# A graph layer's edge spreading: x and clearing moved between DMA queues, and the running sum of ranks as eight bf16 shares

## The chip, the cores and the metric

The kernel runs on one core of one Trainium2 chip. The metric is the device time of one execution, in microseconds. Three executions of the kernel before took 2959.52, 2960.9 and 2969.81 us; the median is 2960.9 us.

## The reference

The input is x (12500 nodes, 256 channels, float32), 212500 edges (src, dst sorted, weight), and the weights of two layers.

```python
# layer 1: a graph product with a residual
h = layernorm(x) @ W                                   # 12500 x 256
agg = segment_sum(h[dst] * edge_weight[:, None], src)  # one row per edge, added up by node
x = x + agg + bias
# layer 2: a feed-forward layer for half of the nodes, chosen by a routing weight
n = layernorm(x)
weights = n @ wr + br
idx = top_k(weights, 6250)[:6249]
y = (gelu(n[idx] @ w1 + b1) @ w2 + b2) * weights[idx]
x = x + (n with y added at idx)
```

## The kernel before

**Stages.** Five blocks follow one another, each ending with all engines: `prepare` (edge lists loaded and turned, constants, the first two pairs of node tiles), `spread`, `finish`, `choose` (the top half) and `ffn`. The change touches `prepare` and `spread`.

**Tiles.** The nodes are 98 tiles of 128 rows. The residual x lies in SBUF as `base` (98 tiles of 128 x 256, 131 kB each). In `prepare` the last 32 tiles of `base` serve as scratch for the edge lists, so their x can only be loaded afterwards.

**spread.** The edges are taken in 104 steps of 2048, in four parts (k = 0 to 3) of 26 steps; a step has four groups of 512 edges. For each group:
- VectorE makes `home` (L707), a 0/1 row over the 98 destination tiles for each edge, and every second group `pick` (L713) from `rel`, the broadcast of each edge's row in the window of h;
- TensorE makes the messages (L867, `pick` times the window of h, fp32) and then, for the next group, the ranks (L849 to L853): the running sum `before_sum` of the edges already put to each tile, plus the counts inside the group. Row 4 of the bank then holds the new running sum, the same in each of the 128 partitions;
- ScalarE copies that row out as the next `before_sum` (L910, `sum_copy`) and then the messages (L929), scaled by the edge's weight;
- VectorE multiplies the ranks with `home` (L771, `found`), adds up (L774) and makes `put_row` (L779);
- GpSimd issues four indirect DMAs (L1005), each scattering 128 message rows of 1028 bytes into `space[k % 2]`, a DRAM buffer with 768 rows for each tile.

In parts 1 to 3 the engines also fetch what the part before has put (`load_rows`), and add it up (L877, L735). In part 0 they instead make h two tiles at a time (`node_sums`, `node_root`, `node_normal`, `node_turn`, `node_product`, `node_copy`, `node_store`).

Buffers `msg` and `put_row` have a slot for each of the four groups of a step. A slot is written again when its four scatters have landed (`scattered`).

**Order.** Each engine's order is written out by hand in `body(k, j, q)`, where q is the step and j its kind: in part 0, j is 0, 1, then 2 for steps 2 to 8, 9, 10, then 11 for steps 11 to 22, 23, 24, 25.

**Clearing.** Rows 416 to 639 of each tile's space are filled with zeros before scatters may reach them (`clear_space`, L336). ScalarE issues this at the end of a step of part 0: 10 tiles after each of steps 0 to 8; after step 9 the last 8 tiles and the rows of 28 extra blocks. GpSimd waits for all of it before step 10. In steps 11 to 24 the second space is cleared likewise, 8 tiles a step.

**x.** SyncE loads tiles 0 to 3 in `prepare` (L401) and 4 to 15 at the start of `spread` (L694); ScalarE loads 16 to 39 after step 0, 40 to 65 after step 1 and the last 32 after step 9 (L956, L959), always behind the clears of that step.

**SyncE** in `spread` loads, for each half step, the window of h (L659) and the broadcast of rel (L661), and in part 0 stores h (L321).

Of the kernel before, what the change touches and what calls it, by code (L numbers as in the profile page):

```python
# [5 lines left out]
P = 128  # L6
# [12 lines left out]
BATCH = 4  # L19
TG = 4  # L20
WEIGHTS = 6
CONSTS = 18
# [9 lines left out]
LISTS = 32  # L32

# [49 lines left out]
def build_constants(nc, kit):  # L83
# [22 lines left out]
    st.wait(g.memset(kit.first_row[:], 1.0))  # L106

    st.wait(g.affine_select(out=kit.first_row[:], in_=kit.first_row[:], compare_op=ALU.is_equal, fill=0.0,
                            base=0, pattern=[[0, P]], channel_multiplier=1))
    st.wait(g.tensor_copy(kit.first_row_r[:], kit.first_row[:]))  # L110
# [10 lines left out]
def build(nc, x, src, dst, wgt, W, bias, wr, br, w1, b1, w2, b2, out):  # L121
# [39 lines left out]
    with ExitStack() as whole:  # L161
# [26 lines left out]
        with ExitStack() as middle:  # L188
            kit.base = sb(middle, "base", [P, NT, D])
            with ExitStack() as edge_ctx:  # L190
# [3 lines left out]
                kit.first_row = sb(edge_ctx, "first_row", [P, P])  # L194
                kit.first_row_r = sb(edge_ctx, "first_row_r", [P, P], F32R)
# [25 lines left out]
                kit.x_loaded = [sem(f"x_loaded{i}") for i in range(6)]  # L221
# [118 lines left out]
def prepare(nc, kit):  # L340
# [8 lines left out]
    with ExitStack() as c:  # L349
# [43 lines left out]
        @block.sync  # L393
        def _(sp):
            for a, t, loaded in ((dst, dst_i, dst_loaded), (src, src_i, src_loaded), (wgt, wgt_f, wgt_loaded)):
                sp.dma_start(t[0:1, 0, :], a[0:E1].rearrange("(o e) -> o e", o=1)).then_inc(loaded, 16)
                sp.dma_start(t[0:1, 1, :], a[E1 - OVER:2 * E1 - OVER].rearrange("(o e) -> o e", o=1)).then_inc(loaded, 16)
                for q0, q1 in ((1, 8), (8, Q)):
                    sp.dma_start(t[q0:q1, :, :], a[q0 * STEP_RUNS * E1 - OVER:q1 * STEP_RUNS * E1 - OVER]
                                 .rearrange("(q g e) -> q g e", g=STEP_RUNS, e=E1)).then_inc(loaded, 16)  # L400
            sp.dma_start(base[:, 0:2 * EARLY, :], x[0:2 * EARLY * P, :].rearrange("(t p) d -> p t d", p=P)  # L401
                         ).then_inc(kit.x_loaded[0], 16)
            sp.wait_ge(consts_ready, CONSTS)
            clear_space(sp, kit, 0, NT - 1, 1, 0, 2 * P, kit.tail_cleared[0])
            clear_space(sp, kit, 0, NT - 1, 1, 2 * P, FLOOR - 2 * P, kit.tail_cleared[0])
# [113 lines left out]
def spread(nc, kit):  # L519
# [5 lines left out]
    with ExitStack() as c:  # L525
# [11 lines left out]
        before_sum = sb(c, "before_sum", [P, NT], F32R)  # L537
# [109 lines left out]
        def _(sp):  # L647
# [28 lines left out]
            def body(k, j, q):  # L676
# [3 lines left out]
                for bt in range(GROUPS_A_STEP):  # L680
                    for item in items(k, j, q, bt):
                        load_rows(k, *item)
                    if bt == 0 and not (k == 0 and j == 0):
                        load_run(k, q, 1)
                    if bt == 2 and not (j == 25 and k == PARTS - 1):
                        load_run(k if j < 25 else k + 1, q + 1, 0)
                    if k == 0 and bt % 2 == 1 and node_lives(j, q, bt, 2):
                        p, b = node_slot(j, q, bt)
                        node_store(kit, sp, p - 2, b)
# [3 lines left out]
            for i, (t0, t1) in enumerate(((2 * EARLY, 4 * EARLY), (4 * EARLY, 4 * EARLY + 8))):  # L693
                sp.dma_start(base[:, t0:t1, :], kit.x[t0 * P:t1 * P, :].rearrange("(t p) d -> p t d", p=P)  # L694
                             ).then_inc(kit.x_loaded[1 + i], 16)
# [3 lines left out]
        def _(dve):  # L699
# [40 lines left out]
            def node_parts(j, q, bt):  # L740
                if bt % 2 == 0:
# [5 lines left out]
                    if j == 9 and bt == 0:  # L747
                        dve.wait_ge(kit.x_loaded[4], 16)
                    if node_lives(j, q, bt, 0):
                        node_sums(kit, dve, p, b)  # L750
                else:
# [5 lines left out]
                    if j == 1 and bt == 3:  # L757
                        dve.wait_ge(kit.x_loaded[3], 16)
                    if j == 10 and bt == 3:
                        dve.wait_ge(kit.x_loaded[5], 32)  # L760
# [79 lines left out]
        def _(pe):  # L840
            t_ = nc.tensor

            def ranks(q, bt):
# [5 lines left out]
                t_.matmul(out[:], lhsT=kit.first_row_r[:], rhs=before_sum[:].unsqueeze(1).to_broadcast([P, BATCH + 1, NT]),  # L849
# [54 lines left out]
        def _(act):  # L904
            def sum_copy(q, bt, part=None):
                t = GROUPS_A_STEP * q + bt
                act.wait_ge(rank_done, t + 1)
                if part is not None:
                    act.activation(counts[0:1, part, :], rank_ps[bt % 2][0:1, BATCH, :], ACT.Copy).then_inc(counts_kept, 1)
                act.activation(before_sum[:], rank_ps[bt % 2][:, BATCH, :], ACT.Copy,  # L910
                               scale=(1.0 if part in (None, PARTS) else 0.0)).then_inc(sum_ready, 1)
# [21 lines left out]
            def body(k, j, q):  # L933
# [9 lines left out]
                if k == 0 and j < 9:  # L943
                    clear_space(act, kit, 0, 10 * q, 10, FLOOR, MAIN * P - FLOOR)
                if k == 0 and j == 9:
                    clear_space(act, kit, 0, 90, NT - 90, FLOOR, MAIN * P - FLOOR)
# [6 lines left out]
                if k == 0 and j in (0, 1, 9):  # L953
                    n = {0: 0, 1: 1, 9: 2}[j]
                    t0, t1 = ((16, 40), (40, NT - LISTS), (NT - LISTS, NT - 1))[n]
                    act.dma_start(base[:, t0:t1, :], kit.x[t0 * P:t1 * P, :].rearrange("(t p) d -> p t d", p=P)  # L956
                                  ).then_inc(kit.x_loaded[3 + n], 16)
                    if n == 2:
                        act.dma_start(base[0:kit.LAST, NT - 1, :], kit.x[N - kit.LAST:N, :]).then_inc(kit.x_loaded[5], 16)  # L959
# [21 lines left out]
            act.activation(before_sum[:], kit.row[:, 0:NT], ACT.Copy, scale=0.0).then_inc(sum_ready, 1)  # L981
# [5 lines left out]
        def _(pool):  # L987
            def body(k, j, q):
                if j == 0 and k < 2:
                    pool.wait_ge(kit.tail_cleared[k], 32)  # L990
                if k == 0 and j == 10:
                    pool.wait_ge(kit.space_cleared[0], 16 * 11)
                if j == 0 and k > 0:
                    pool.wait_ge(kit.space_cleared[k % 2], 16 * {1: 14, 2: 12, 3: 15}[k])
# [833 lines left out]
```

## Time and profile before

| | |
|---|---|
| profiled execution | 2965.41 us |
| its span (first to last instruction) | 2963.5 us |
| granted TensorE clock, mean | 0.944 |
| PE busy | 2514.8 us (85%) |
| DVE busy | 1893.3 us (64%) |
| ACT busy | 1054.9 us (36%) |
| POOL busy | 1900.0 us (64%) |
| POOL, scatters of L1005 | 1664, 971 ns each |
| DMA | 705.15 MB, 238 GB/s over the span |

PE is TensorE's matmuls, DVE VectorE, ACT ScalarE, POOL GpSimd; a q behind a name (ACTq, SPq) is the engine's sequencer, which issues the DMAs. Shares are over the whole span, so they are means over stages with different limits. "Idle before" is the time an engine stood still just before an instruction, with what it is thought to have waited for behind the arrow; "issue" is idle time for which the profile shows no other engine's work.

### The profile page before, as it was taken

The numbers are of one execution on the slowest core, as the hardware profiler recorded it, in microseconds if no ns is written. First come the engines' busy times: TensorE is split into PE (matmuls) and PEld (weight loads), VectorE is DVE, ScalarE is ACT, GpSimd is POOL, SyncE is SP. The second block draws the span as 40 slices with busy tenths as digits, with TensorE's granted clock in tenths as the row PEclk, the third lists the DMA queues.
The fourth block names the chain that finished last, engine by engine and source line by source line (L and its number), as shares of the span: only waits on it lengthen the run. The fifth ranks groups of instructions, "written<-read, shape, count | busy, mean of one in ns | idle before, by whom it ended". The sixth has DMA issues, their size and how long they took to land. (4 is left out here: it accounts for less than half of the span.)

```text
span 2963.5 us, 50997 instructions
## 1 busy us (share of the span) xinstructions
PE 2514.8 (85%) x12659; PEld 2043.0 (69%) x12659; DVE 1893.3 (64%) x4128; ACT 1054.9 (36%) x3300; POOL 1900.0 (64%) x1848
## 2 busy tenths in 40 slices
PE   4677477767899999899999989999997699539997
PEld 3455355555788778688877767888776588429996
DVE  4455366555677666576766656777665599866664
ACT  3455255544333334333333333333333022122221
POOL 1566377677677767777777777777777155542443
PEclk8899799989999999999999999999999899759999
DMA  4988878799999999699999868999996799721222
GB/s 118 290 240 247 217 240 253 236 245 250 282 281 293 279 276 288 214 294 286 277 283 279 265 218 272 294 286 279 278 270 210 246 353 352 279 96 30 42 45 37
DMA packets 313254, 705.15 MB, mean 238 GB/s; under 512 B 45211, under 2 KB 158508, under 8 KB 312858
## 3 DMA queue, kind: packets, MB, share of 16 engines
q1 hardware_dynamic: 159624, 384.69, 45.5%
q0 software_dynamic: 89264, 231.89, 23.1%
q10 hardware_dynamic: 64279, 87.56, 10.3%
q8 instruction: 36, 0.59, 0.1%
q14 instruction: 51, 0.42, 0.0%
HBM read 378.97 MB, written 325.00 MB: 238 GB/s over the span
## 5 line engine op out<-in xcount | busy, mean ns | idle before, releaser
L1005 POOL DMA_INDIRECT space<-msg,put_row x1664 | 1615.2, 971 | 676.7 <-issue 420.4
L867 PE MATMUL msg_ps<-window,pick 128*128 128x256 f32 x3328 | 818.1, 390 | 142.1 <-ACT msg L929 128.9
L867 PEld LDWEIGHTS msg_ps<-window,pick 128*128 128x128 f32 x3328 | 638.0, 194 | 260.3 <-ACT msg L929 137.2
L877 PE MATMUL agg_ps<-held_rows,hot 128*128 128x256 f32 x2940 | 710.8, 388 | 29.1 <-DVE base L735 29.0
L929 ACT ACTIVATE msg<-msg_ps,cur 128x256 f32<-128x256 f32 x1664 | 648.9, 476 | 1.2 <-PE msg_ps L867 1.0
L877 PEld LDWEIGHTS agg_ps<-held_rows,hot 128*128 128x128 f32 x2940 | 538.5, 191 | 99.4 <-DVE base L735 24.2
L910 ACT ACTIVATE before_sum<-rank_ps 128x98 fp32r<-128x98 f32 x416 | 104.5, 251 | 1025.0 <-PE rank_ps L853 985.3
L771 DVE TENSOR_TENSOR found<-rank_ps,home 128x392 f32<-128x392 f32 x416 | 233.7, 562 | 280.8 <-ACT before_sum L910 279.9
L713 DVE TENSOR_TENSOR pick<-rel,known_ps 128x1024 f32<-128x1024 bf16 x208 | 252.7, 1215 | 145.0 <-DMA rel<-rel_rows 140.0
L779 DVE SCALAR_TENSOR_TENSOR put_row<-edges,rank 128x4 int32<-128x4 f32 x416 | 67.8, 163 | 324.0 <-DMA space<-msg,put_row 303.7
L707 DVE TENSOR_TENSOR home<-edges,known_ps 128x392 bf16<-128x392 f32 x416 | 232.0, 558 | 30.5 <-issue 14.2
L725 DVE TENSOR_TENSOR hot<-held_rows,known_ps 128x640 f32<-128x640 f32 x294 | 239.1, 813 | 17.0 <-DMA held_rows<-space 16.2
L849 PE MATMUL rank_ps<-before_sum,first_row_r 128*128 128x490 f32 x416 | 242.4, 583 | 7.3 <-DVE home L707 7.3
L853 PE MATMUL rank_ps<-home,ones_bf 128*128 128x392 bf16 (+3 forms) x1664 | 246.8, 270 | 0.0
L774 DVE TENSOR_REDUCE rank<-found 128x4 f32<-128x392 f32 x416 | 231.6, 557 | 7.1
L853 PEld LDWEIGHTS rank_ps<-home,ones_bf 128*128 128x128 bf16 x1664 | 164.8, 99 | 70.3 <-issue 1.4
L311 PE MATMUL agg_ps<-held_rows 128*128 128x256 f32 x376 | 111.3, 447 | 101.1 <-ACT held_rows L283 101.1
L1153 PE MATMUL last_agg_ps<-held_rows,last_hot 128*128 128x256 f32 x700 | 162.2, 389 | 34.9 <-DVE last_hot L1337 34.8
L1644 POOL DMA_INDIRECT out<-base,to_row x49 | 78.8, 1609 | 162.0 <-DVE base L1707 150.7
L1153 PEld LDWEIGHTS last_agg_ps<-held_rows,last_hot 128*128 128x128 f32 x700 | 134.2, 194 | 61.1 <-DVE last_hot L1337 41.9
L311 PEld LDWEIGHTS agg_ps<-held_rows 128*128 128x128 f32 x376 | 77.8, 218 | 120.8 <-ACT held_rows L283 109.8
L1210 POOL TENSOR_TENSOR junk<-xn,wr_sb 128x1024 f32<-128x1024 f32 (+1 forms) x25 | 57.8, 2312 | 152.8 <-DVE wts L1272 96.8
(199 smaller groups left out, 2519.7 us busy)
## 6 DMA issues: line engine op xcount, KB each, us to landing
held_rows<-space SPq DMA_DIRECT2D x360, 642.5 KB, 6.7
rel<-rel_rows SPq DMA_DIRECT2D x208, 256.0 KB
window<-h_rows SPq DMA_DIRECT2D x208, 128.0 KB
space<-msg,put_row POOLq DMA_INDIRECT x1664
space<-zero ACTq DMA_DIRECT2D x13, 1799.0 KB, 10.9
more_rows<-space SPq DMA_DIRECT2D x32, 642.5 KB, 6.4
space<-zero ACTq DMA_DIRECT2D x9, 2248.8 KB, 13.7
space<-zero ACTq DMA_DIRECT2D x4, 3598.0 KB, 45.0
```

The source lines that it names most:

```text
L707: vec.tensor_tensor(home[:, bt % 2, :, :], own.unsqueeze(2).to_broadcast([P, BATCH, NT]), row_known.unsqueeze(1).to_broadcast([P, BATCH, N ...
L713: vec.tensor_tensor(pick[:, g, :], rel[:, g, :], col_known.to_broadcast([P, RUN_EDGES]), ALU.is_equal).then_inc(pick_ready, 1)
L725: vec.tensor_tensor(hot[:, ring % 2, :, :] if main else extra_hot[:], tags.unsqueeze(2).to_broadcast([P, m, P]), tag_known.unsqueeze(1).to ...
L771: multiplied = st.mark(vec.tensor_tensor(found[:], rank_ps[bt % 2][:, 0:BATCH, :], home[:, bt % 2, :, :], ALU.mult))
L774: summed = st.mark(vec.tensor_reduce(rank[:], found[:], op=ALU.add, axis=AX.X))
L849: t_.matmul(out[:], lhsT=kit.first_row_r[:], rhs=before_sum[:].unsqueeze(1).to_broadcast([P, BATCH + 1, NT]), start=True, stop=False, skip ...
L853: last = t_.matmul(out[:, i + 1:BATCH + 1, :], lhsT=kit.ones_b[:], rhs=own[:, i:i + 1, :].to_broadcast([P, BATCH - i, NT]), start=False, s ...
L867: last = t_.matmul(msg_ps[half][:, i, :], lhsT=pick[:, g, e0:e0 + P], rhs=window[:, g, :], start=True, stop=True)
L877: last = t_.matmul(agg_ps[ring % 2][:, 0, :], lhsT=hot[:, ring % 2, m, :], rhs=data[:, m, 0:D], start=(m == 0), stop=(m == MAIN - 1))
L929: last = act.activation(msg[:, bt, kk, 0:D], msg_ps[half][:, i, :], ACT.Copy, scale=cur[:, g, WGT, k0 + kk:k0 + kk + 1])
L1005: pool.indirect_dma_start(out=space[k % 2], out_offset=bass.IndirectOffsetOnAxis(ap=put_row[:, bt, kk:kk + 1], axis=0), in_=msg[:, bt, kk, ...
L1153: last = t_.matmul(agg_ps[i % RING][:, 0 if n < NT else m, :], lhsT=hot[:, i % RING, m, :], rhs=data[:, m, 0:D], start=(m == 0 or n >= NT) ...
```

## The change

In `prepare`, SyncE issues the x of tiles 4 to 65 and two clears of 15 tiles each (tiles 0 to 29 of the first space), behind its wait for the constants and ahead of the two small clears of the last tile. ScalarE then clears 7 tiles instead of 10 after each of steps 0 to 8 (tiles 30 to 92) and 5 instead of 8 after step 9, and loads no x. The x of the last 32 tiles comes from SyncE: three tiles in step 1, four in each of steps 2 to 8, the last (partly filled) one in step 9. GpSimd waits for 13 clears instead of 11 before step 10.

The ranks' first product took row 0 of `before_sum` through a matrix that was one in row 0 and zero elsewhere, in fp32r. Now `before_sum` is bf16. Its rows 0 to 7 hold the running sum plus 1280 plus a shift of -3.5 to 3.5, rounded to bf16, which between 1024 and 2048 keeps multiples of 8; row 8 holds 1280. The stationary matrix `share` takes an eighth of each of the rows 0 to 7 and subtracts row 8, so that the roundings cancel. Scale and bias of the sum copy are then operands in SBUF, one value for each partition, instead of immediates.

```diff
+CLEARED = 30
+SHARES = 8
+SHARE_BASE = 1280.0
 ...
-    st.wait(g.memset(kit.first_row[:], 1.0))
-
-    st.wait(g.affine_select(out=kit.first_row[:], in_=kit.first_row[:], compare_op=ALU.is_equal, fill=0.0,
-                            base=0, pattern=[[0, P]], channel_multiplier=1))
-    st.wait(g.tensor_copy(kit.first_row_r[:], kit.first_row[:]))
+    for tile, first, second in ((kit.share_f, 1.0 / SHARES, -1.0), (kit.share_scale, 1.0, 0.0)):
+        st.wait(g.memset(tile[:], 0.0))
+        st.wait(g.affine_select(out=tile[:], in_=tile[:], compare_op=ALU.is_gt, fill=first,
+                                base=1 - SHARES, pattern=[[0, tile.shape[1]]], channel_multiplier=1))
+        st.wait(g.affine_select(out=tile[:], in_=tile[:], compare_op=ALU.not_equal, fill=second,
+                                base=-SHARES, pattern=[[0, tile.shape[1]]], channel_multiplier=1))
+    st.wait(g.tensor_copy(kit.share[:], kit.share_f[:]))
+    st.wait(g.tensor_scalar(kit.share_bias[:], kit.col[:], SHARE_BASE - (SHARES - 1) / 2, None, ALU.add))
+    st.wait(g.affine_select(out=kit.share_bias[:], in_=kit.share_bias[:], compare_op=ALU.not_equal, fill=SHARE_BASE,
+                            base=-SHARES, pattern=[[0, 1]], channel_multiplier=1))
 ...
 # prepare, SyncE
             sp.wait_ge(consts_ready, CONSTS)
+            for i, (t0, t1) in enumerate(((2 * EARLY, 16), (16, NT - LISTS))):
+                sp.dma_start(base[:, t0:t1, :], x[t0 * P:t1 * P, :].rearrange("(t p) d -> p t d", p=P)
+                             ).then_inc(kit.x_loaded[1 + i], 16)
+            for h in range(0, CLEARED, 15):
+                clear_space(sp, kit, 0, h, 15, FLOOR, MAIN * P - FLOOR)
             clear_space(sp, kit, 0, NT - 1, 1, 0, 2 * P, kit.tail_cleared[0])
             clear_space(sp, kit, 0, NT - 1, 1, 2 * P, FLOOR - 2 * P, kit.tail_cleared[0])
 ...
 # spread, SyncE, after the loads of bt 2
+                    if k == 0 and j == 1 and bt == 3:
+                        sp.dma_start(base[:, NT - 4:NT - 1, :], tile_rows(kit.x, NT - 4, 3, P)).then_inc(kit.x_step, 16)
+                    if k == 0 and j == 2 and bt == 3:
+                        sp.wait_ge(kit.x_step, 16 * (q - 1))
+                        hold(kit, sp)
+                        sp.dma_start(base[:, bass.ds(4 * q + (NT - LISTS - 8), 4), :],
+                                     tile_rows(kit.x, 4 * q + (NT - LISTS - 8), 4, P)).then_inc(kit.x_step, 16)
+                    if k == 0 and j == 9 and bt == 3:
+                        sp.dma_start(base[0:kit.LAST, NT - 1, :], kit.x[N - kit.LAST:N, :]).then_inc(kit.x_rest, 16)
 ...
             load_run(0, 0, 0)
             load_run(0, 0, 1)
-            for i, (t0, t1) in enumerate(((2 * EARLY, 4 * EARLY), (4 * EARLY, 4 * EARLY + 8))):
-                sp.dma_start(base[:, t0:t1, :], kit.x[t0 * P:t1 * P, :].rearrange("(t p) d -> p t d", p=P)
-                             ).then_inc(kit.x_loaded[1 + i], 16)
 ...
 # TensorE
-                t_.matmul(out[:], lhsT=kit.first_row_r[:], rhs=before_sum[:].unsqueeze(1).to_broadcast([P, BATCH + 1, NT]),
+                t_.matmul(out[:], lhsT=kit.share[:], rhs=before_sum[:].unsqueeze(1).to_broadcast([P, BATCH + 1, NT]),
 ...
 # ScalarE
-                act.activation(before_sum[:], rank_ps[bt % 2][:, BATCH, :], ACT.Copy,
-                               scale=(1.0 if part in (None, PARTS) else 0.0)).then_inc(sum_ready, 1)
+                act.activation(before_sum[:], rank_ps[bt % 2][:, BATCH, :], ACT.Identity, bias=kit.share_bias[:],
+                               scale=(kit.share_scale[:] if part in (None, PARTS) else 0.0)).then_inc(sum_ready, 1)
 ...
                 if k == 0 and j < 9:
-                    clear_space(act, kit, 0, 10 * q, 10, FLOOR, MAIN * P - FLOOR)
+                    clear_space(act, kit, 0, 7 * q + CLEARED, 7, FLOOR, MAIN * P - FLOOR)
                 if k == 0 and j == 9:
-                    clear_space(act, kit, 0, 90, NT - 90, FLOOR, MAIN * P - FLOOR)
+                    clear_space(act, kit, 0, 63 + CLEARED, NT - 63 - CLEARED, FLOOR, MAIN * P - FLOOR)
                     clear_space(act, kit, 0, kit.extra0[0], EXTRA, MAIN * P, P)
 ...
-                if k == 0 and j in (0, 1, 9):
-                    n = {0: 0, 1: 1, 9: 2}[j]
-                    t0, t1 = ((16, 40), (40, NT - LISTS), (NT - LISTS, NT - 1))[n]
-                    act.dma_start(base[:, t0:t1, :], kit.x[t0 * P:t1 * P, :].rearrange("(t p) d -> p t d", p=P)
-                                  ).then_inc(kit.x_loaded[3 + n], 16)
-                    if n == 2:
-                        act.dma_start(base[0:kit.LAST, NT - 1, :], kit.x[N - kit.LAST:N, :]).then_inc(kit.x_loaded[5], 16)
 ...
 # GpSimd
                 if k == 0 and j == 10:
-                    pool.wait_ge(kit.space_cleared[0], 16 * 11)
+                    pool.wait_ge(kit.space_cleared[0], 16 * 13)
```

VectorE's waits for x follow: one in step 0, one in step 1, and one for the rest at the end of step 10.

## Rows read from the trace of the kernel before

**Rows 1.** GpSimd in order of time: start us, us, operation [idle before].
```profile
1400.09 0.97 POOL L1005 DMA_INDIRECT space<-msg,put_row  x1 [0.30 <-issue]
1401.36 0.97 POOL L1005 DMA_INDIRECT space<-msg,put_row  x1 [0.30 <-issue]
```

**Rows 2.** TensorE in order of time, a little later in the same stretch.
```profile
1404.74 0.58 PE L849 MATMUL rank_ps<-before_sum,first_row_r 128*128 128x490 f32 x1
1405.17 0.34 PE L851 MATMUL rank_ps<-home,before 128*128 128x392 bf16 x1
1405.34 0.59 PE L853 MATMUL rank_ps<-home,ones_bf 128*128 128x392 bf16 x4
...
1409.54 0.58 PE L849 MATMUL rank_ps<-before_sum,first_row_r 128*128 128x490 f32 x1
```

**Rows 3.** GpSimd in order of time: first scatters of steps 0, 3, 10, 26, and the last.
```profile
64.49 1.21 POOL L1005 DMA_INDIRECT space<-msg,put_row  x1 [57.48 <-ACT msg L929]
...
145.31 0.97 POOL L1005 DMA_INDIRECT space<-msg,put_row  x1 [2.54 <-ACT msg L929]
...
344.61 0.97 POOL L1005 DMA_INDIRECT space<-msg,put_row  x1 [34.88 <-ACT msg L929]
...
688.99 0.97 POOL L1005 DMA_INDIRECT space<-msg,put_row  x1 [0.30 <-issue]
...
2297.94 0.97 POOL L1005 DMA_INDIRECT space<-msg,put_row  x1 [0.30 <-issue]
```

**Rows 4.** ScalarE and its DMA issues in order of time, part 0.
```profile
307.16 1.02 ACTq L336 DMA_DIRECT2D space<-zero  x2
308.21 15.95 ACTq L956 DMA_DIRECT2D base<-in_x  x1
...
342.63 0.25 ACT L910 ACTIVATE before_sum<-rank_ps 128x98 fp32r<-128x98 f32 x1 [34.01 <-issue]
...
401.79 0.35 ACTq L336 DMA_DIRECT2D space<-zero  x1
...
618.91 0.32 ACTq L336 DMA_DIRECT2D space<-zero  x1
```

**Rows 5.** VectorE in order of time: the first pick, and one of step 6.
```profile
55.66 1.22 DVE L713 TENSOR_TENSOR pick<-rel,known_ps 128x1024 f32<-128x1024 bf16 x1 [0.61 <-DMA rel<-rel_rows]
...
228.50 1.22 DVE L713 TENSOR_TENSOR pick<-rel,known_ps 128x1024 f32<-128x1024 bf16 x1 [2.94 <-DMA rel<-rel_rows]
```

**Rows 6.** Groups by shape, whole span: busy us, mean ns | idle before us.
```profile
L929 ACT ACTIVATE msg<-msg_ps,cur 128x256 f32<-128x256 f32 x1664 | 648.9, 476 | 1.2 <-PE msg_ps L867 1.0 <-issue 0.2
...
L910 ACT ACTIVATE before_sum<-rank_ps 128x98 fp32r<-128x98 f32 x416 | 104.5, 251 | 1025.0 <-PE rank_ps L853 985.3 <-issue 39.7
...
L274 ACT ACTIVATE held_rows<-base,shift,std 128x256 f32 x76 | 41.0, 590 | 0.0
```

**Rows 7.** SyncE's waits up to 60 us, and its load of x in prepare.
```profile
SPq L349 <- PEq L349: 41.5, 1, 41.5
...
L401 SPq DMA_DIRECT2D base<-in_x x1: 438/438/438, 5.4 to 5.4; - x1
...
DMA to landing us min/median/max: 14.2/14.2/14.2
```

**Rows 8.** By stretch: us, busy (x) of PE, PEld, DVE, ACT, POOL; clock, DMA share, GB/s.
```profile
5.00:15.00 10.00, 0.00 (x0) 0.00 (x0) 5.42 (x3) 0.00 (x0) 1.75 (x8) 1.00 1.02 246
80.00:85.00 5.00, 3.53 (x19) 2.56 (x18) 4.17 (x10) 3.04 (x12) 3.89 (x4) 1.00 1.02 296
325.00:330.00 5.00, 0.00 (x0) 0.00 (x0) 0.00 (x0) 0.00 (x0) 0.00 (x0) 0.50 1.12 145
336.00:344.00 8.00, 0.24 (x1) 0.24 (x2) 1.08 (x2) 1.37 (x6) 0.00 (x0) 0.50 1.08 347
```

**Rows 9.** The two clears that ScalarE issues after step 9: time to landing.
```profile
DMA to landing us min/median/max: 10.9/20.4/29.9
```

More of the change, by code:

```diff
@@ L21 @@
 WEIGHTS = 6
-CONSTS = 18
+CONSTS = 24
 NFIELD = 4
@@ L193, in build @@
                 kit.zero = sb(edge_ctx, "zero", [P, 2 * kit.ROWLEN])
-                kit.first_row = sb(edge_ctx, "first_row", [P, P])
-                kit.first_row_r = sb(edge_ctx, "first_row_r", [P, P], F32R)
+                kit.share_f = sb(edge_ctx, "share_f", [P, P])
+                kit.share = sb(edge_ctx, "share", [P, P], BF16)
+                kit.share_scale = sb(edge_ctx, "share_scale", [P, 1])
+                kit.share_bias = sb(edge_ctx, "share_bias", [P, 1])
                 kit.limit = sb(edge_ctx, "limit", [1, PARTS, NT])
@@ L220, in build @@
                 kit.h_stored = [sem(f"h_stored{i}") for i in range(2)]
-                kit.x_loaded = [sem(f"x_loaded{i}") for i in range(6)]
+                kit.x_loaded = [sem(f"x_loaded{i}") for i in range(3)]
+                kit.x_step = sem("x_step")
+                kit.x_rest = sem("x_rest")
                 kit.last_cleared = sem("last_tile_cleared")
@@ L536, in spread @@
         rank = sb(c, "rank0", [P, BATCH])
-        before_sum = sb(c, "before_sum", [P, NT], F32R)
+        before_sum = sb(c, "before_sum", [P, NT], BF16)
         counts = sb(c, "counts", [1, PARTS + 1, NT])
@@ L746, in node_parts @@
                         dve.wait_ge(kit.x_loaded[2], 16)
-                    if j == 9 and bt == 0:
-                        dve.wait_ge(kit.x_loaded[4], 16)
                     if node_lives(j, q, bt, 0):
@@ L756, in node_parts @@
                         add_bias(p - 1)
-                    if j == 1 and bt == 3:
-                        dve.wait_ge(kit.x_loaded[3], 16)
                     if j == 10 and bt == 3:
-                        dve.wait_ge(kit.x_loaded[5], 32)
+                        dve.wait_ge(kit.x_step, 16 * 8)
+                        dve.wait_ge(kit.x_rest, 16)
             def add_bias(p):
@@ L979, in node_parts @@
                         node_normal(kit, act, p, b)
-            act.activation(before_sum[:], kit.row[:, 0:NT], ACT.Copy, scale=0.0).then_inc(sum_ready, 1)
+            act.activation(before_sum[:], kit.row[:, 0:NT], ACT.Identity, bias=kit.share_bias[:], scale=0.0).then_inc(sum_ready, 1)
             act.activation(cur[:, 0, :, :], edges[:, 0, 0, :, :], ACT.Copy).then_inc(cur_ready, 1)
@@ L991, in body @@
                 if k == 0 and j == 10:
-                    pool.wait_ge(kit.space_cleared[0], 16 * 11)
+                    pool.wait_ge(kit.space_cleared[0], 16 * 13)
                 if j == 0 and k > 0:
-                    pool.wait_ge(kit.space_cleared[k % 2], 16 * {1: 14, 2: 12, 3: 15}[k])
+                    pool.wait_ge(kit.space_cleared[k % 2], 16 * {1: 14, 2: 14, 3: 15}[k])
                 if j == 0 and k >= 2:
```

## The prediction

> **What bounds the kernel now.** I read the costliest groups first, then GpSimd's scatters in order of time, then the same stretch on TensorE, then ScalarE's and SyncE's DMA issues and the DMA rate by stretch.
>
> The spread stage is 104 steps of four groups of 512 edges, each group four scatters on GpSimd, 1664 in all. In the middle of the stage two scatters start 1.27 us apart, 0.97 busy and 0.30 between them [rows 1], so a group costs 5.10 us and a step 20.4 us, and no other engine can make it less. TensorE repeats its group every 4.80 us there, from 1404.74 to 1409.54 [rows 2], 0.3 us less than GpSimd needs. The pace holds nearly everywhere from part 1 on: from the scatter at 688.99 (the first of step 26) to the last one at 2297.94 plus its 1.27 us are 1610.2 us, and 78 steps at 20.4 are 1591.2 [rows 3]. Only 19 us are lost there. Part 0 (steps 0 to 25) takes 688.99 - 64.49 = 624.5 us against 530.4, so 94 us are lost there, and this is where an edit can earn anything [rows 3]. They are lost in three places:
> - steps 0 to 2: 64.49 to 145.31, 80.8 us where the floor is 61.2;
> - steps 3 to 9: 145.31 to 310.03 (344.61 less the 34.88 waited, plus the usual 0.30), 164.7 us where the floor is 142.8;
> - between steps 9 and 10: a gap to 344.61, 34.6 us [rows 3].
> The rest, some 18 us, lies in the other steps.
>
> The gap is ScalarE's: at 308.21 its queue issues 31 tiles of x behind two clears, that issue alone holds the engine 15.95 us, and the next sum copy starts at 342.63 after 34.01 us of "issue" [rows 4]. Steps 3 to 9, each but the last behind a clear of 10 tiles, take 23.5 us (164.7/7); steps 13 to 22, behind clears of 8 tiles, take 21.7 (401.79 to 618.91, ten steps) [rows 4]. What is late in the slower ones is the broadcast of rel: at 228.50 VectorE had waited 2.94 us for it [rows 5].
>
> **The change, part by part.**
>
> **The ranks' product.** The fp32r product streams 490 columns in 0.43 us (1404.74 to 1405.17), the bf16 one beside it 392 in 0.17 (1405.17 to 1405.34) [rows 2]; as bf16, 490 take 0.17 x 490/392 = 0.21 us, so TensorE saves 0.22 us a group, 91 us over 416 groups. From part 1 on GpSimd covers all of it: a group of 4.6 instead of 4.8 us still waits for one of 5.10. In part 0 the next group's chain runs through the product, so there it can be worth up to 104 x 0.22 = 23 us. But the sum copy that follows on ScalarE changes from immediates (251 ns) to two operands read from a tile, bias and scale. The nearest rows are the message copy with one such operand, 476 ns, and the normalisation with two, 590 ns, both of 256 columns [rows 6]: 114 ns for one more, 228 for two, at most 104 x 0.23 = 24 us in part 0 with no gain beside it. The copy stands in the same chain as the product (product, sum copy, then VectorE's `found` and ScalarE's message copies behind it), so the two cancel. I take 0, and keep -23 and +24. In later parts one sum copy and four message copies are 0.25 + 4 x 0.48 = 2.2 us of 5.1, and cover it.
>
> The Trainium skill, "ScalarE: Activation LUTs", section "What ACT_TABLE_LOAD costs", says that each operand read from a [128,1] tile adds some 93 ns to an ACTIVATE and that neighbours overlap; that speaks against this edit. The rows agree in sign and roughly in size (114 ns). By the page's figure the copy would grow by an estimated 0.19 us, and the pair would come out 0.03 us a group ahead, 3 us in part 0.
>
> **The constants.** Three GpSimd instructions go and nine come before SyncE's wait in the first block; they are small and a micro or two in all. That block ends for SyncE only after 41.5 us of waiting for the others [rows 7], which covers them. Without cover: 2 us.
>
> **x and the first clears on SyncE's queue.** In the first block SyncE now issues tiles 4 to 65 of x (62 x 131 kB = 8.13 MB) and clears 30 tiles (30 x 224 rows x 1028 B = 6.91 MB) ahead of the two small clears (0.43 MB). Issuing them will hold SyncE, as it held ScalarE at 308.21, but inside its 41.5 idle us. With the rel list and the first h rows of ScalarE's queue (0.95 MB) that is 16.4 MB. The queue's last present load lands at 5.4 + 14.2 = 19.6 us [rows 7]. x alone ran at 347 GB/s, a clear with little beside it at 296 [rows 8]: 8.13/0.347 + 8.27/0.296 = 23.4 + 27.9 = 51.3 us, so the queue is empty at 71. The first window and rel of the spread stage are issued on SyncE's queue behind all this. Now `pick` starts at 55.66, 0.61 us after it could [rows 5]; then it starts at 71 + 0.384/0.296 = 72.4, 16.8 us later, and the first scatter moves from 64.49 to 81.3. What was free, idle DMA time before the spread stage, covers only part of it. At 347 GB/s for all, the first scatter is at 77; at the 246 GB/s of the loads at the start [rows 8], at some 97.
>
> The Trainium skill, "DMA: Bandwidth & Descriptors", section "Queues, rings and completion order", says that SP and ACT each own one ring on each of the same 16 engines, and that descriptors of a ring are consumed in order. That is the rule that speaks against the edit: by it a small load cannot overtake the clears; were it not so, `pick` would be only a few us late and the change would give some 12 us more. No row here decides it; a load behind that much on its own queue does not occur in the trace.
>
> In return steps 0 to 2 lose their 24 and 26 tiles of x and 3 of 10 tiles of clear each. I give them 21.3 us each, a little under the 21.7 of steps 13 to 22: 81.3 + 63.9 = 145.2, as before (145.31). The start earns nothing.
>
> **Steps 3 to 9.** The clear falls from 10 tiles (2.30 MB) to 7 (1.61), and steps 2 to 8 get 4 tiles of x (0.52 MB) from SyncE, issued behind the load of rel, with a wait for the x of the step before; behind it on the queue stand the h store and the next loads, but that x is a step (20 us) old, so it costs nothing. The sum of 2.13 MB lies between the 8 and the 10 tile steps: (2.13 - 1.84)/(2.30 - 1.84) of the way from 21.7 to 23.5 is 22.8; as less of it is clears, nearer 22. I take 22.4: seven steps 156.8 us instead of 164.7, to 302.0. Bounds 20.4 and 23.5 a step.
>
> **Between steps 9 and 10.** The 31 tiles are gone from ScalarE's queue, so its stall goes. Next comes GpSimd's own wait for all clears before step 10 (13 of them now). The two clears issued at 307.2 landed 10.9 and 29.9 us later [rows 9], that is at 337.4, and the second ran at 145 GB/s with nothing beside it [rows 8]: it is slow by itself and stays (28 extra blocks). Only the first shrinks, from 8 tiles to 5: 0.69/0.296 = 2.3 us. The new issue comes at 302.0 - 2.9 = 299.1, the landing 27.9 later at 327.0, the scatter at about 327.5 instead of 344.61: 17.1 us earlier, of which the stage before gave 8. So of the 34.6 us only some 9 are earned. After that four groups lie ready for GpSimd, 1 us more. The later waits (14 clears for part 2) count the same DMAs and are met early.
>
> **Sum.** 0 + 0 + 0 + 8 + 9 + 1 = 18 us. The profiled execution took 2965.4 us (span 2963.5); the median of the three runs is 2960.9. 2965.4 - 18 = 2947.4 in a profile, 2943 as a median.
>
> **The rivals.**
> (a) More comes back: the first scatter at 77 and steps 0 to 9 at the floor, 281; clears issued 2.9 earlier, landing 27.9 later, 306.5; 38 us less, 2 more in the later steps: 2921. For it: the wait seen inside such a step is the one for rel [rows 5], and it may go as a whole. Against: the clears and x still come, and steps 13 to 22 with less to move were not at the floor.
> (b) The start costs more: 16.4 MB at 246 GB/s take 66.7 us, first scatter 97, 15.4 later than in my sum: 2958.
> (c) Slower: the clears in one piece drop to the 145 GB/s that the extra blocks showed and x to 246: 7.34/0.145 = 50.6 instead of 24.8, and 33.0 instead of 23.4, 35.4 us more: 2978. It decides once the first scatter is later than about 114. Against: those extra blocks are 1028 B pieces, these clears 2056 B, and 8 tiles of them landed in 10.9 us [rows 9].
> (d) The rank edit costs what the sum copy adds and gives nothing: +20 to 24 us in part 0: 2965. Against: product and copy are in one chain.
>
> **Chances.** My case 0.45 (own range 2933 to 2956), (a) 0.15, (b) 0.18, (c) 0.10, (d) 0.12. The bound of 0.5% is 14.8 us, so faster means under 2946.1: 0.29 of my case and (a), 0.44; same 0.44; slower (c) and a little of (d), 0.12. Range 2918 to 2970.
>
> **What would show it.** Right: first scatter near 81 with a `pick` that waited some 15 us or more for rel; ScalarE's longest "issue" idle gone; a wait of some 25 us of GpSimd before step 10; step 10 near 327; sum copy at 440 to 480 ns; product near 370 ns; later parts still 1.27 us a scatter. Wrong: a first scatter near 65 or beyond 95, a step 10 before 310, scatters of later parts not at 1.27, or a TensorE clock that falls in the later parts, where I count on the present one.

## The result, and the profile after

The changed kernel took 2935.5 us as the median of four runs (2928.52 to 2935.85), against 2962.75 us for the kernel before on the same chip (2959.52 to 2969.81): a ratio of 0.9903, 95% interval 0.9887 to 0.9918, and 27.3 us less between the two medians. Forecast were 2943 us and 18 us. By the forecast's own bound of 0.5% that is faster, which it had given a chance of 0.44. The profiled execution has a span of 2933.9 us where it was 2963.5, at the same granted clock (0.943 and 0.944).

GpSimd's scatters in order of time, the rows that answer to [rows 3] (start us, us, operation, idle before):

```profile
85.28 1.24 POOL L1018 DMA_INDIRECT space<-msg,put_row  x1 [76.32 <-ACT msg L949]
...
148.80 0.96 POOL L1018 DMA_INDIRECT space<-msg,put_row  x1 [0.30 <-issue]
...
327.29 0.96 POOL L1018 DMA_INDIRECT space<-msg,put_row  x1 [25.34 <-DMA space<-zero]
...
673.09 0.96 POOL L1018 DMA_INDIRECT space<-msg,put_row  x1 [0.87 <-ACT msg L949]
...
2274.35 0.96 POOL L1018 DMA_INDIRECT space<-msg,put_row  x1 [0.30 <-issue]
```

The rows are the first scatters of steps 0, 3, 10 and 26, and the last one; they hold most of the account. Steps 3 to 9 end at 327.29 - 25.34 + 0.30 = 302.25.

| stretch | before, us | after, us | earned | forecast |
|---|---|---|---|---|
| start of the program to step 3 | 145.3 | 148.8 | -3.5 | 0 |
| steps 3 to 9 | 164.7 | 153.5 | 11.2 | 8 |
| gap ahead of step 10 | 34.6 | 25.0 | 9.6 | 9 |
| steps 10 to 25 | 344.4 | 345.8 | -1.4 | 1 |
| parts 1 to 3, to the last scatter's end | 1610.2 | 1602.5 | 7.7 | 0 |
| all that follows | 664.3 | 658.3 | 6.0 | 0 |

The lines add up to the 29.6 us between the two profiled executions. The last line is not shown to be an effect of the change: over all the kernels profiled below that stretch takes between 656 and 665 us, and those with and without the change overlap. Single profiles scatter by some us in the other lines too: on one chip, kernels with the same clears, x and scatters differed by up to 9 us in the line of parts 1 to 3 (e5 and e7 below).

SyncE's queue at the start, and VectorE's first pick behind it, which answer to [rows 5, 7]:

```profile
8.99 9.88 SPq L417 DMA_DIRECT2D base<-in_x  x2
18.92 46.99 SPq L348 DMA_DIRECT2D space<-zero  x4
67.54 0.39 SPq L676 DMA_DIRECT2D window<-h_rows  x1
67.98 1.27 SPq L678 DMA_DIRECT2D rel<-rel_rows  x1
```

```profile
76.28 1.22 DVE L736 TENSOR_TENSOR pick<-rel,known_ps 128x1024 f32<-128x1024 bf16 x1 [4.62 <-DMA rel<-rel_rows]
```

SyncE was busy issuing until 65.9: the two rows at 8.99 and 18.92 together cover 57 us, although nothing in them waits on a semaphore. Its first load of the spread stage went out at 67.54, and VectorE then stood idle only 4.62 us for it. VectorE's waits between 50 and 300 us say the same; its longest single one is for the end of the first block:

```profile
DVE known_ps L837 <- PEq L361: 30.2, 1, 30.2
DVE pick L736 <- DMA rel<-rel_rows: 16.2, 8, 4.6
```

What the DMA engines did meanwhile, by stretch (columns as in [rows 8]):

```profile
20.00:45.00 25.00, 13.48 (x81) 12.04 (x82) 7.49 (x20) 13.09 (x27) 0.00 (x0) 0.86 1.10 355
45.00:70.00 25.00, 2.88 (x12) 1.72 (x12) 2.88 (x7) 1.09 (x3) 0.00 (x0) 0.59 0.89 287
```

The DMA engines carried 355 and 287 GB/s there. That is 16.1 MB in 50 us, close to the estimate's 16.4 MB in 51.

The clears after step 9, in time to landing [rows 9]: the small one 7.0, the extra blocks 29.5 us, as before.

```profile
DMA to landing us min/median/max: 7.0/18.3/29.5
```

TensorE in a stretch of a later part, to be read beside [rows 2]; the first line is from the kernel before and stands there just ahead of its product at 1404.74, the others are from the changed kernel:

```profile
1403.20 1.89 PE L867 MATMUL msg_ps<-window,pick 128*128 128x256 f32 x8
```

```profile
1402.06 1.89 PE L887 MATMUL msg_ps<-window,pick 128*128 128x256 f32 x8
1403.79 0.37 PE L869 MATMUL rank_ps<-before_sum,share 128*128 128x490 bf16 x1
1404.00 0.33 PE L871 MATMUL rank_ps<-home,before 128*128 128x392 bf16 x1
...
1408.54 0.37 PE L869 MATMUL rank_ps<-before_sum,share 128*128 128x490 bf16 x1
```

The groups of the scatters and of the sum copy in the changed kernel, beside [rows 6]:

```profile
L1018 POOL DMA_INDIRECT space<-msg,put_row x1664 | 1599.1, 961 | 667.2 <-issue 420.1 <-ACT msg L949 182.4 <-DVE put_row L799 39.3
...
L930 ACT ACTIVATE before_sum<-rank_ps,share_bias,share_scale 128x98 bf16<-128x98 f32 x412 | 178.2, 432 | 957.1 <-PE rank_ps L873 951.6 <-issue 5.6
```

The matmul behind the product now starts 0.21 us after it (1403.79 to 1404.00), as forecast. But the product itself starts 1.73 us after the message products (1402.06 to 1403.79), where it started 1.54 us after them (1403.20 to 1404.74), so nearly all of that is given back: from one product to the next are 4.75 us where there were 4.80. This is not TensorE waiting for a slower engine. Between 900 and 1860 us the commonest distance is 4.79 in the kernel before and in e1, e6 and e7 below, which have an fp32r product, and 4.76 in the changed kernel and in e2, whatever the copy. The bf16 product is worth some 0.03 us a group, not 0.22. The copy takes 432 ns, a little under the 440 to 480 expected. By the Trainium skill, "ScalarE: Activation LUTs", section "What ACT_TABLE_LOAD costs", the copy would have grown by two times 93 ns; it grew by 181, and the trace agrees with the page better than with the 228 ns that I took from the nearest rows. The row that nothing in the forecast asked for is that of the scatters: one now takes 961 ns where it took 971, and those 10 ns are paid 1664 times by the engine that sets the pace.

### The profile page after: what moved, and what is told of

It is laid out like the page before. It is cut to its first block and busy times, and to the rows that moved or that the text cites. A ratio compares the mean times of both kernels' runs of the same rounds, so it can differ in the third digit from the quotient of the medians.

```text
span 2933.9 us, 51042 instructions
## 1 busy us (share of the span) xinstructions
PE 2496.6 (85%) x12659; PEld 2035.9 (69%) x12659; DVE 1895.3 (65%) x4128; ACT 1126.3 (38%) x3300; POOL 1885.8 (64%) x1854
## 5 line engine op out<-in xcount | busy, mean ns | idle before, releaser
L1018 POOL DMA_INDIRECT space<-msg,put_row x1664 | 1599.1, 961 | 667.2 <-issue 420.1
L930 ACT ACTIVATE before_sum<-rank_ps,share_bias,share_scale 128x98 bf16<-128x98 f32 x412 | 178.2, 432 | 957.1 <-PE rank_ps L873 951.6
L748 DVE TENSOR_TENSOR hot<-held_rows,known_ps 128x640 f32<-128x640 f32 x294 | 239.2, 814 | 20.8 <-DMA held_rows<-space 19.4
L869 PE MATMUL rank_ps<-before_sum,share 128*128 128x490 bf16 x416 | 155.1, 373 | 22.1 <-DVE home L730 22.1
L1808 ACT ACTIVATE act_out<-up_ps,b_sb 128x512 f32<-128x512 f32 (+1 forms) x104 | 69.1, 665 | 222.3 <-PE up_ps L1769 222.3
```

Source lines behind the costliest of these rows:

```text
L748: vec.tensor_tensor(hot[:, ring % 2, :, :] if main else extra_hot[:], tags.unsqueeze(2).to_broadcast([P, m, P]), tag_known.unsqueeze(1).to ...
L1018: pool.indirect_dma_start(out=space[k % 2], out_offset=bass.IndirectOffsetOnAxis(ap=put_row[:, bt, kk:kk + 1], axis=0), in_=msg[:, bt, kk, ...
```

## The experiments

In the runs below the kernel before took some 2940 us instead of 2963. So each kernel is read by its ratio to the kernel before beside it. e1 to e4, e9 to e11 and the changed kernel again ran on one chip, e5 to e8 on another; marks in time are read within a chip where a few us matter. "Step n" is the start of its first scatter. e10 is the kernel before in all but a 64 byte shift and takes the same time, so its trace stands in for it on the first of these chips.

**e1: the moves alone.** The changed kernel with the product, the sum copy, their constants and tiles of the kernel before.

```diff
-                t_.matmul(out[:], lhsT=kit.share[:], ...
+                t_.matmul(out[:], lhsT=kit.first_row_r[:], ...
-    ... ACT.Identity, bias=kit.share_bias[:], scale=(kit.share_scale[:] if ... else 0.0))
+    ... ACT.Copy, scale=(1.0 if part in (None, PARTS) else 0.0))
```

> The kernel before with the moves of x and clears alone; ranks, sum copy and SBUF tiles as before. Theory M (the moves earn some 15 to 18 us in part 0, and the faster scatters, 961 ns instead of 971, come with the ranks' edit): scatters at 971 ns, first scatter near 85, step 10 near 328, step 26 near 673, total some 15 to 17 us less than before (about 2946). Rival (the scatter's pace comes with the moves, or with the chip of the day): scatters at 961, total near 2935.

Measured: ratio 0.9936 (0.9912 to 0.9960), 18.8 us less; scatters 973 ns; step 0 at 83.97, step 10 at 320.50, step 26 at 657.02. The moves earn about what they were forecast to earn; the interval spans 12 to 26 us. Against e10, step 3 comes 4.6 us later (147.16 for 142.53), steps 3 to 9 are 14.6 us shorter and the gap 9.8.

**e2: the ranks alone.** The kernel before with the shares, and x and clears where they were.

```diff
-                kit.first_row_r = sb(edge_ctx, "first_row_r", [P, P], F32R)
+                kit.share = sb(edge_ctx, "share", [P, P], BF16)
...
-                t_.matmul(out[:], lhsT=kit.first_row_r[:], ...
+                t_.matmul(out[:], lhsT=kit.share[:], ...
```

> The kernel before with the ranks' product in shares alone; x and clears as before. Theory M: part 0 as before within 3 us (first scatter 64.5, step 10 near 344, step 26 near 689), scatters at 961 ns, so 10 ns x 1664 = 16 us at most and some 12 to 13 us less in all (about 2949). Rival (d) of the prediction: the longer sum copy costs 20 us in part 0. Rival: no change at all (2961), the pace belongs to something else.

Measured: ratio 0.9963 (0.9949 to 0.9978), 11 us less; scatters 962 ns; step 0 at 65.61, step 10 at 339.37, step 26 at 679.61. Part 0 takes 614.0 us, in e10 611.9; parts 1 to 3 take 1590.8 us, in e10 1607.8. So part 0 earns nothing, and what is earned lies in the later parts. The two halves add up to the whole within their intervals: 0.64% and 0.37% against 0.97%.

**e5: six more small instructions on GpSimd.** Is it the place of the scatter loop's code?

```diff
+    for _ in range(6):
+        st.wait(g.memset(kit.eps[:], EPS))
     st.wait(g.memset(kit.first_row[:], 1.0))
```

> The kernel before with six more small fills of eps among GpSimd's constants and nothing else. Open is why the scatters take 961 to 962 ns in kernels with the ranks' edit and 971 to 973 ns without it; the tiles' addresses are out. Theory C (where the scatter loop's code lies, which six more instructions ahead of it move): scatters at 961 ns, total some 12 us less than the kernel before. Theory P (the fp32r product): 971 ns and no change in the total.

Measured: ratio 1.0001 (0.9988 to 1.0013), scatters 971 ns. Six more instructions ahead do not give the faster scatter. That does not rule out the place of code altogether: this edit did change another indirect DMA of GpSimd, the gather of `xn_rows` in a later stage. The two rows are of the kernel before and of e5:

```profile
L1634 POOL DMA_INDIRECT base<-xn_rows,from_row x49 | 49.3, 1006 | 21.5 <-issue 14.3 <-DVE from_row L1672 7.2
```

```profile
L1636 POOL DMA_INDIRECT base<-xn_rows,from_row x49 | 50.2, 1024 | 21.6 <-issue 14.3 <-DVE from_row L1674 7.3
```

**e6: the ranks' edit with an fp32r product.** The lines are against e2.

```diff
-                kit.share = sb(edge_ctx, "share", [P, P], BF16)
+                kit.share = sb(edge_ctx, "share", [P, P], F32R)
...
-        before_sum = sb(c, "before_sum", [P, NT], BF16)
+        before_sum = sb(c, "before_sum", [P, NT], F32R)
```

> The kernel before with the ranks' edit in fp32r: shares, constants and the sum copy's two tile operands as in the edit, but the share matrix and before_sum are fp32r, so TensorE's product is as long as before (583 ns). Theory P (the product's stream or its reads slow the scatters): scatters at 971 ns, total some 12 us above the kernel with the edit in bf16. Theory C (code): 961 ns. Rival (d) of the prediction: product long and copy long together cost up to 20 us in part 0 (step 26 at 700 instead of 680); if product and copy are in one chain, as predicted, step 26 comes 10 to 20 us later than with bf16.

Measured: ratio 0.9978 (0.9961 to 0.9994); scatters 960 ns with the product at 581 ns and the copy at 432. So the scatter's time does not go by the product. Part 0 takes 679.81 - 63.99 = 615.8 us, against 614.0 with the bf16 product in e2 (another chip): the 10 to 20 us that I expected from a longer chain did not come. A product worth 0.03 us a group could give part 0 some 3 us at most.

**e7: the sum copy alone.**

```diff
-                act.activation(before_sum[:], rank_ps[bt % 2][:, BATCH, :], ACT.Copy,
-                               scale=(1.0 if part in (None, PARTS) else 0.0)).then_inc(sum_ready, 1)
+                act.activation(before_sum[:], rank_ps[bt % 2][:, BATCH, :], ACT.Identity, bias=kit.zero[:, 0:1],
+                               scale=(kit.ones[:, 0:1] if part in (None, PARTS) else 0.0)).then_inc(sum_ready, 1)
```

> The kernel before, the sum copy alone changed: Identity with a bias (zero) and a scale (one) read from tiles; product and constants as before. Copy at 430 ns instead of 251. By the prediction's chain it costs part 0 up to 0.18 us x 104 = 19 us (step 26 near 705 against 689) and nothing later. Rival: off the chain, within 4 us of the kernel before.

Measured: ratio 1.0003 (0.9991 to 1.0016), scatters 971 ns, the copy at 433; step 26 at 677.00, part 0 takes 612.7 us, less than in e5 on the same chip (618.1). No cost of the copy's 0.18 us shows, in part 0 either, where the forecast had up to 19 us. With e6 it follows that product and copy do not cancel in one chain, as I had argued: the copy costs nothing that these runs can see, and the product hardly gives anything.

**e3 and e9: the addresses.** The changed kernel with unused tiles that push `put_row` and `msg` back.

```diff
                 kit.share_bias = sb(edge_ctx, "share_bias", [P, 1])
+                sb(edge_ctx, "pad0", [P, 48])     # e3: [P, 62]
...
         before_sum = sb(c, "before_sum", [P, NT], BF16)
+        sb(c, "pad1", [P, 96], BF16)              # e3: [P, NT]
```

> The changed kernel with two unused tiles (248 and 196 bytes a partition) that put msg, put_row and all that lies behind them back at the SBUF addresses of the kernel before. If the scatter's 961 ns come from where msg and put_row lie, this one has 971 ns and takes some 13 us more than the changed kernel (about 2948). If they come from the bf16 product, the sum copy or the program's code, it has 961 ns and takes as long as the changed kernel (2935).

> The changed kernel with two unused tiles of 192 bytes a partition, so that edges, before_sum, put_row and msg lie exactly at the addresses of the kernel before (198720 for put_row, 198784 for msg); e3 had missed them by 96 bytes. Theory A (the scatter's 961 or 971 ns go by where put_row and msg lie): 971 ns, and some 12 us more than the changed kernel beside it. Rival R (they go by something else that the ranks' edit brings): 961 ns, no difference.

Measured: e3 ratio 0.9916 (0.9894 to 0.9939), scatters 960 ns, but its tiles had missed the old places by 96 bytes. e9, with all of them exactly there: ratio 0.9913 (0.9899 to 0.9927), scatters 959 ns.

**e10: the addresses, from the other side.** The kernel before, its tiles at the addresses of e6.

```diff
+                sb(edge_ctx, "pad0", [P, 16])
                 kit.limit = sb(edge_ctx, "limit", [1, PARTS, NT])
```

> The kernel before with one unused tile of 64 bytes a partition ahead of limit, which puts put_row and msg at the addresses they had in e6 (198784 and 198848), where the scatters took 960 ns. Theory A: 960 ns and some 12 us less than the kernel before, with nothing else changed. Rival R: 971 ns, no difference.

Measured: ratio 1.0000 (0.9985 to 1.0016), scatters 974 ns. Addresses are out, both ways. The groups of the scatters (busy us, mean ns | idle before) of e9 and then of e10, on one chip:

```profile
L1020 POOL DMA_INDIRECT space<-msg,put_row x1664 | 1596.6, 959 | 653.4 <-issue 430.6 <-ACT msg L951 169.1 <-DVE put_row L801 29.6
```

```profile
L1006 POOL DMA_INDIRECT space<-msg,put_row x1664 | 1620.3, 974 | 657.3 <-issue 429.8 <-ACT msg L930 198.2 <-DVE put_row L780 29.3
```

Over all profiles: with the edit's nine constants 959 to 962 ns (the changed kernel twice, e2, e3, e4, e6, e8, e9, e11), without them 971 to 974 (before, e1, e5, e7, e10). On the two chips of the experiments parts 1 to 3 take 1590 to 1595 us in the eight kernels of the first kind and 1600 to 1608 in the four of the second; 10 ns for each of their 1248 scatters are 12.5 us. The first pair, 1602.5 and 1610.2 us, shows only part of it.

By itself none of these makes the difference: the product's length (e6), the copy's operands (e7), six more instructions (e5), the addresses (e9, e10). What the nine instructions leave in SBUF is not the likely cause either, for an instruction that runs ahead of them splits the kernels in the same way: GpSimd's first `iota`, which fills `row` at 3.1 us, the first of the nine only at 4.64. The kernel before, then the changed one (busy us, mean ns | idle before):

```profile
L99 POOL IOTA row<- 128x128 f32 x1 | 0.2, 237 | 0.1
```

```profile
L102 POOL IOTA row<- 128x128 f32 x1 | 0.2, 243 | 0.1
```

It takes 237 or 238 ns in the five kernels without the nine instructions and 242 or 243 in the nine profiles with them, while the memset of `zero` just behind it takes 527 or 528 in all. That points to something about the program as a whole, such as which instructions it holds for GpSimd and where their code lies. One of the nine is a `tensor_scalar`, which GpSimd otherwise first runs after the scatters. None of this was tried, and why a scatter changes by 10 ns stays open.

**e4: the extra blocks cleared early.** The gap ahead of step 10 was forecast to be the landing of those 28 blocks.

```diff
+                if k == 0 and j == 1:
+                    clear_space(act, kit, 0, kit.extra0[0], EXTRA, MAIN * P, P)
                 if k == 0 and j == 9:
                     clear_space(act, kit, 0, 63 + CLEARED, NT - 63 - CLEARED, FLOOR, MAIN * P - FLOOR)
-                    clear_space(act, kit, 0, kit.extra0[0], EXTRA, MAIN * P, P)
```

> The changed kernel with the clear of the 28 extra blocks issued by ScalarE after step 1 instead of step 9; the same bytes. Theory (that clear's own 30 us hold GpSimd before step 10): the wait before step 10 falls from 25 to some 5 us, that of the clear of 5 tiles, steps 2 and 3 lose 3 to 8 us to the moved clear, total 12 to 17 us less than the changed kernel (about 2920). Rival (it hampers the start as much as it held step 10, since its writes are slow wherever they stand): total within 4 us of the changed kernel.

Measured: ratio 0.9862 (0.9838 to 0.9887). GpSimd's wait ahead of step 10:

```profile
311.29 0.95 POOL L1019 DMA_INDIRECT space<-msg,put_row  x1 [2.56 <-DMA space<-zero]
```

25 us have become 2.56. Steps 0 to 9 with the gap take 224.2 us (87.09 to 311.29), on the same chip 239.2 in the changed kernel run again: 15.0 less, the moved clear's own cost included (step 2 takes 26.99 us). But step 0 came 4.1 us later than there, with nothing changed ahead of it, so step 10 came 10.9 us earlier. In the total 0.29% are left, some 9 us, less than the 12 to 17 expected; the intervals of the two ratios overlap a little (e4's ends at 0.9887, the other begins at 0.9873).

**e8 and e11: where the 30 clears go.** Both are e4 with only the x of tiles 4 to 65, and the two small clears behind it, in the first block; e8 issues the clears on SyncE behind the first two pairs of loads, e11 on ScalarE's queue at the start of the spread stage.

```diff
-            for h in range(0, CLEARED, 15):          # prepare, SyncE
-                clear_space(sp, kit, 0, h, 15, FLOOR, MAIN * P - FLOOR)
...
             load_run(0, 0, 1)
+            for h in range(0, CLEARED, 15):          # e8: spread, SyncE; e11: spread, ScalarE, with act
+                clear_space(sp, kit, 0, h, 15, FLOOR, MAIN * P - FLOOR)
```

> The kernel of e4 (extra blocks cleared after step 1) with the 30 early clears issued on SyncE's queue behind the first two loads of window and rel instead of in the first block; the x of tiles 4 to 65 stays early. Theory (a load on a queue waits for all that was issued before it there): with x alone ahead, the first pick starts near 57 and the first scatter near 66 instead of 87; steps 0 to 2 then lose some 10 us to the 6.9 MB of clears beside them; total 5 to 12 us less than e4. Rival (the DMA bytes must go anyway): all that the start earns is lost in steps 0 to 2, step 3 no earlier than in e4.

> e8 with the 30 early clears on ScalarE's queue at the start of the spread stage instead of SyncE's behind its first loads. Theory (only loads behind the clears on the same queue wait for them all): first scatter at 64 as in e8, step 0 takes 22 to 28 us instead of 38.5, total 3 to 10 us less than e8 and e4. Rival (the clears fill the DMA engines whatever queue they come from): step 0 again near 38 us, total as e8.

Measured, e8: ratio 0.9876 (0.9856 to 0.9897), step 0 at 64.01, step 1 at 102.55, step 3 at 150.21. The start is 23 us earlier than in e4 and step 3 only 4.6, read across two chips. So nearly all that the start earned was lost again in steps 0 to 2, as the rival had it, and the total is not below e4's. SyncE's queue in e8 and the pick that waited:

```profile
54.05 4.23 SPq L348 DMA_DIRECT2D space<-zero  x2
66.16 7.24 SPq L674 DMA_DIRECT2D window<-h_rows  x1
73.44 2.77 SPq L676 DMA_DIRECT2D rel<-rel_rows  x1
```

```profile
89.80 1.22 DVE L736 TENSOR_TENSOR pick<-rel,known_ps 128x1024 f32<-128x1024 bf16 x1 [18.66 <-DMA rel<-rel_rows]
```

Measured, e11: ratio 0.9847 (0.9827 to 0.9868), the lowest of all, though its interval overlaps those of e4 and e8: 2894.5 us where the kernel before takes 2939.7 and the changed one 2908.0 on the same chip. Step 0 at 72.48 (I expected 64), step 1 at 96.90, step 3 at 145.58. Of its 13.5 us over the changed kernel some 9 are e4's moved clear; what is left over e4 (0.15%, some 4 us, for 3 to 10 expected) is not clear of noise. Its waits for rel are 6.14 us at the first pick and 3.75 at the third:

```profile
63.92 1.22 DVE L734 TENSOR_TENSOR pick<-rel,known_ps 128x1024 f32<-128x1024 bf16 x1 [6.14 <-DMA rel<-rel_rows]
...
83.37 1.22 DVE L734 TENSOR_TENSOR pick<-rel,known_ps 128x1024 f32<-128x1024 bf16 x1 [3.75 <-DMA rel<-rel_rows]
```

With the same 6.9 MB of clears issued, the pick behind a small load that followed them on their queue stood idle 18.66 us, and the picks behind loads on the other queue 6.14 and 3.75. So the rule of the Trainium skill, "DMA: Bandwidth & Descriptors", section "Queues, rings and completion order", that descriptors of one ring are consumed in order, which the forecast could only cite, agrees with these rows.

**The changed kernel again,** beside e9, e10 and e11, without any edit.

> The changed kernel once more, on the chip of this call, beside which the three above are read. By the parts (e1 0.64% and e2 0.37% less than the kernel before) it takes 1.0% less than the kernel before; scatters at 960 ns, first scatter 82 to 87, GpSimd's wait before step 10 some 25 us.

Measured: ratio 0.9891 (0.9873 to 0.9909), 2908.0 us; scatters 959 ns; step 0 at 83.02, the wait ahead of step 10 23.66 us, step 10 at 322.17.

## Why the prediction was right, and where it was not

The range and the direction held, and the size was short: 18 us of the 27.3 were foreseen. The moves were foreseen in kind and nearly in size; the ranks' edit earned in a way that no step of the forecast has.

- **The bound.** Right. GpSimd's scatters set the pace in all kernels, and what a kernel earned or lost it earned in part 0, or by the scatter itself. That TensorE's gain would be covered in the later parts could not be tested, as it was hardly there.
- **The moves.** Forecast 18 us, measured 18.8 in e1, closer than its terms deserve: the start lost 3.5 to 4.6 us for a forecast of 0, and steps 3 to 9 gave 11.2 (14.6 in e1 against e10) for 8. These errors cancel. The gap's term was right as a mechanism too: ScalarE's 34 us stall went and was replaced by GpSimd's wait for the extra blocks, 25.34 us where some 25 were named. e4 shows that it is those blocks. That step 10 came at 327.29 for 327.5 is luck in part: step 3 was 3.6 us later than forecast, and the steps behind it made that up.
- **The start: right size, wrong place of the wait.** The step said that the issuing "will hold SyncE ... but inside its 41.5 idle us" and that `pick` would then wait for rel. SyncE was held until 65.9, VectorE's wait for the end of the first block lasted to 66.4 instead of 49.7, and `pick` waited 4.62 us. Both are the same bytes draining, seen from the issuing side, so the first scatter came at 85.28 for 81.3. The trace of before holds a row that shows it: the 15.95 us that I read were only half of ScalarE's stall. The other half was the issue of a single tile behind those 31, and together they make the 34 us:

```profile
324.19 18.40 ACTq L959 DMA_DIRECT2D base<-in_x  x1
```

  So a small issue behind a long queue was held there for as long as the large one ahead of it, and the clears on SyncE's queue were held in the same way. My test in the last part ("a `pick` that waited some 15 us or more for rel") failed. Steps 0 to 2 took 21.2 us each, as forecast.
- **Steps 3 to 9.** 21.9 us each for 22.4, of which 0.16 are the scatters' pace.
- **The ranks: the term that missed.** I took 0 for it and kept -23 and +24. Part 0 did get nothing, but not because product and copy cancel in one chain. The 0.22 us of the product were misread: I took the distance from its start to the next matmul's start, and left out that the product also starts earlier behind the matmuls ahead of it. From product to product it is some 0.03 us, 3 us in part 0. The copy's longer time shows no cost at all (e7). The edit still earned 11 us (e2), through a scatter that is 10 ns shorter in every part. "Later parts still 1.27 us a scatter" was one of my conditions, and it failed: they are 1.26 apart. Nothing in the trace of before could show that, and its cause is not found. A bound for the ranks that lay in part 0 only was too narrow in kind; what bounds a stage can itself change its price.
- **Rivals.** (d) is out by e7. (a) did not come, but what it named was there to be had in part: in e11 the first scatter comes at 72.48 where the changed kernel run again on that chip has 83.02, and GpSimd's wait ahead of step 10 is 3.5 us where that has 23.66. (b) had the first scatter at 97 and (c) beyond 114; it came at 85.28.

## What to carry to other kernels

Count a DMA issue by what is queued ahead of it: here a sequencer that issued some 15 MB in one go was itself held until most of it had moved (47 us), and took the block's end with it. Put bulk transfers on a queue on which nothing small is urgent (the waits fell from 18.66 to 6.14 and 3.75 us, though the total's gain is not clear of noise), and a slow one (here the 28 extra blocks at 145 GB/s) well ahead of the wait that collects it. When a stage runs at one engine's pace, compare the mean time of that engine's instruction first: 10 ns there outweighed all that the product and the copy changed. And read the saving of a pipelined matmul from one repeat of the loop to the next, not from its own start to the next start.

## What the hardware showed that was not expected

- The scatter's time is 959 to 962 or 971 to 974 ns, by the program, and the same within 3 ns on the chips of the experiments and in the first pair. A 128x128 `iota` at the start of the program splits the kernels likewise, 237 or 238 and 242 or 243 ns.
- The product of 490 columns in bf16 instead of fp32r moved the next matmul's start from 0.42 to 0.21 us behind its own, and its own from 1.54 to 1.73 us behind the matmuls ahead: 4.76 instead of 4.79 us a group.
- The issue of 30 tiles of clears and the two small ones behind 62 tiles of x held the queue for 46.99 us; with nothing but x ahead the two small clears were through after 20.82 us (e8, from 18.39 to 39.2). The same 30 tiles, issued when little was queued, held it for 4.23 us. Before, 31 tiles behind two clears had held ScalarE 15.95 us [rows 4].
- The kernel before took 2963 us in the first runs and 2940 to 2941 on two chips later, 0.8% apart. Whether that is the chip or the occasion is not shown, so only ratios to the kernel before beside it are compared.
